# Eight of the 32 sign pieces of the ternary down weight, done in the first two feed-forward tiles

### What is the reference?

```python
def _weight_quant(w):
    scale = 1.0 / jnp.clip(jnp.mean(jnp.abs(w)), 1e-05)
    wq = jnp.clip(jnp.round(w * scale), -1.0, 1.0) / scale
    return w + jax.lax.stop_gradient(wq - w)
...
def _bitlinear(x, w):
    return jnp.einsum('bsi,oi->bso', _act_quant(x), _weight_quant(w))
gate = jax.nn.silu(_bitlinear(x, w_gate))
up = _bitlinear(x, w_up)
return _bitlinear(gate * up, w_down)
...
x = L0_attn_x                      # (4, 4096, 1024) float32
x = x + _layernorm(_L0_attn_ref(_layernorm(x, axis=-1), L0_attn_wqkv, L0_attn_wo), axis=-1)
x = x + _layernorm(_L0_ffn_ref(_layernorm(x, axis=-1), L0_ffn_w_gate, L0_ffn_w_up, L0_ffn_w_down), axis=-1)
```

### Which lines change?

The steps of the attention now hold 24 pieces, one every 16 steps. The other eight are loaded from the end of the attention on, into the two halves of `outb`, which is free until the third tile; ScalarE does one of their 16 sign passes behind each of the 16 Silus of tiles 0 and 1, GpSimd adds them between its small steps for the norms, and only the first down product waits for them, piece by piece.

```diff
--- before.py
+++ after.py
@@ -147,9 +147,10 @@
              for u in range(7)}
 SUM_STEP = {7 + 5 * k: k for k in range(NSUM)}
 SUM_LOAD = {9 + 5 * k: k + 1 for k in range(NSUM)}
-SIGN_LOW = {182 + 12 * k: k for k in range(32)}
-SIGN_HIGH = {187 + 12 * k: k for k in range(32)}
-SIGN_LOAD = {189 + 12 * k: k + 1 for k in range(31)}
+NSIGN = 24
+SIGN_LOW = {182 + 16 * k: k for k in range(NSIGN)}
+SIGN_HIGH = {187 + 16 * k: k for k in range(NSIGN)}
+SIGN_LOAD = {189 + 16 * k: k + 1 for k in range(NSIGN - 1)}
 LAST_FILL = next(x for x in range(NX) if EVENT_UPTO[x] == NE)
 OUT_STEP = LAST_FILL + 5
 FRONT_STEP = OUT_STEP + 2
@@ -312,6 +313,7 @@
     d_rb = sem("d_rb")
     d_w = [sem("d_w%d" % i) for i in range(2)]
     d_ws = sem("d_ws")
+    d_wl = [sem("d_wl0"), sem("d_wl1")]
     d_wo = sem("d_wo")
     d_ct = [sem("d_ct0"), sem("d_ct1")]
     d_xr = [sem("d_xr0"), sem("d_xr1")]
@@ -591,7 +593,7 @@
                 load_x1(0)
         store_tail(7)
         e.wait_ge(g_w, 64)
-        e.wait_ge(g_sg, 32)
+        e.wait_ge(g_sg, NSIGN)
         e.wait_ge(t_qk, NX)
         load_x1(1)
         for i in range(-1, 18):
@@ -779,9 +781,14 @@
             if j < 16:
                 e.wait_ge(v_mv1, j + 1)
                 rstd(mv1, rs1, g_r1)
+            if i in (0, 1):
+                add_signs(NSIGN + 4 * i)
             if j < 16:
                 e.wait_ge(v_mv2, j + 1)
                 rstd(mv2, rs2, g_r2)
+            if i in (0, 1):
+                for r in range(1, 4):
+                    add_signs(NSIGN + 4 * i + r)
             if 0 <= k < 16:
                 o = (k % 4) * 2
                 e.wait_ge(v_mv3, k + 1)
@@ -951,6 +958,33 @@
         evacuate(e, 63)
         e.activation(warm[:], cc[:, 0:1], AF.Silu)
 
+        def load_late(r):
+            e.dma_start(outb[:, (r % 2) * 1024:(r % 2 + 1) * 1024],
+                        w_in[2].ap().rearrange("(a p) f -> p a f",
+                                               p=128)[:, r, :]
+                        ).then_inc(d_wl[r % 2], 16)
+
+        def sign_late(r, high):
+            w = outb[:, (r % 2) * 1024:(r % 2 + 1) * 1024]
+            if high:
+                e.wait_ge(g_sg, r)
+                e.activation(sgn[:], w, AF.Sign, bias=cc[:, 3:4],
+                             scale=wscl[:, 2:3], saturate=False
+                             ).then_inc(s_hi, 1)
+                if r + 2 < 32:
+                    e.wait_ge(s_lo, r + 1)
+                    e.wait_ge(s_hi, r + 1)
+                    load_late(r + 2)
+            else:
+                e.wait_ge(d_wl[r % 2], 16 * ((r - NSIGN) // 2 + 1))
+                e.activation(wdS[:, r * 1024:(r + 1) * 1024], w, AF.Sign,
+                             bias=cc[:, 2:3], scale=wscl[:, 2:3],
+                             saturate=False).then_inc(s_lo, 1)
+
+        e.wait_ge(g_w, 64)
+        e.wait_ge(s_hi, NSIGN)
+        load_late(NSIGN)
+        load_late(NSIGN + 1)
         for i in range(16):
             e.wait_ge(v_sgu, i + 1)
             for c in range(8):
@@ -962,6 +996,8 @@
                              lp[:, pa * 512:(pa + 1) * 512], AF.Silu,
                              scale=sgu[:, (i % 2) * 2:(i % 2) * 2 + 1]
                              ).then_inc(s_silu, 1)
+                if x < 2 * (32 - NSIGN):
+                    sign_late(NSIGN + x // 2, x % 2 == 1)
             e.wait_ge(v_hsc, i + 1)
             for qh in range(4):
                 h = hbuf[:, qh * 1024:(qh + 1) * 1024]
@@ -1641,6 +1677,8 @@
                 e.wait_ge(v_dr, ti)
             for ni in range(2):
                 for ic in range(32):
+                    if ti == 0 and ni == 0 and ic >= NSIGN:
+                        e.wait_ge(g_sg, ic + 1)
                     ho = (ti % 2) * 4096 + ic * 128
                     i = e.matmul(
                         dp[:, ni * 512:(ni + 1) * 512], hqT[:, ho:ho + 128],
```

### Where does the old version spend its time?

The page is one execution under the profiler, slowest core; times in us unless marked ns, Lnnn a source line. Parts: engine busy times, 40 slices in busy tenths (PEclk is TensorE's granted clock), DMA queues, the critical chain, the costliest instruction groups (busy, mean ns, idle before and its releaser), DMA issues.

```text
span 2036.7 us, 43470 instructions; the slowest of 8 cores (2017.3 to 2036.7 us)
## 1 busy us (share of the span) xinstructions
PE 1837.8 (90%) x15317; PEld 997.4 (49%) x15364; DVE 1401.8 (69%) x1995; ACT 1006.7 (49%) x1162; POOL 838.6 (41%) x614
## 2 busy tenths in 40 slices
PE   4889999687897999899989987799999999999997
PEld 2344444454555666566656654344444444444443
DVE  6666767676686888888878868465556666655653
ACT  4256463476776777787777765322122222222221
POOL 4534543476574568777777767100000000000000
PEclk9999999899899999999999998899999999999999
DMA  8789885635435252524334252222322222232111
GB/s 267 217 248 289 260 232 166 178 108 154 137 122 160 60 149 74 151 85 134 108 114 107 81 118 82 52 47 59 66 52 57 63 52 53 68 71 54 37 37 52
DMA packets 186522, 235.38 MB, mean 116 GB/s; under 512 B 127294, under 2 KB 149438, under 8 KB 177982
## 3 DMA queue, kind: packets, MB, share of 16 engines
q1 hardware_dynamic: 162236, 129.83, 23.9%
q10 hardware_dynamic: 13824, 67.12, 10.4%
q0 software_dynamic: 10256, 35.66, 6.5%
HBM read 175.70 MB, written 33.78 MB: 103 GB/s over the span
## 4 chain that ended last, share of the span: by engine, by line
PE 66%; DMA 9%; DVE 8%; issue 5%; ACT 4%; DVEq 3%; ACTq 2%; POOLq 1%; POOL 1%; SPq 1%
PE lp L1631 22%; PE dp L1645 11%; PE mp L1465 6%; DVE pm L1128 5%; PE kqp L1376 5%; PE ob L1552 4%; PE st L1506 4%; PE vp L1394 3%; PE st L1517 3%; PE ob L1561 3%; PE cp L1576 2%; DMA wsg<-wdt 2%; DMA fold<-mt 2%; DMA den<-ev 1%; ACT pT L932 1%
## 5 line engine op out<-in xcount | busy, mean ns | idle before, releaser
L932 ACT ACTIVATE pT<-st 128x1024 bf16<-128x1024 f32 x512 | 504.1, 1022 | 243.0 <-PE st L1517 178.8
L1128 DVE TENSOR_REDUCE pm<-mp 128x2 f32<-128x1024 f32 (+2 forms) x376 | 430.2, 1144 | 94.5 <-PE mp L1465 56.7
L1465 PE MATMUL mp<-kS,qS 64*128 64x512 bf16 x1248 | 297.3, 356 | 64.2 <-DVE pm L1128 49.0
L1136 DVE TENSOR_REDUCE pm<-mp 128x1 f32<-128x512 f32 x376 | 256.4, 682 | 90.0 <-PE mp L1465 51.7
L1506 PE MATMUL st<-fold,steps_s 64*128 64x512 bf16 (+1 forms) x1152 | 247.9, 375 | 56.0 <-ACT pT L932 30.1
L961 ACT ACTIVATE sgb<-lp,pm 128x512 f32<-128x512 f32 x128 | 87.9, 687 | 424.4 <-PE lp L1631 424.4
L1631 PE MATMUL lp<-wgS,xqT 128*128 128x512 fp8e4 x1024 | 243.6, 381 | 13.2 <-DMA xqT<-xq_s 13.2
L772 POOL TENSOR_SCALAR pm<-pm 128x1 f32<-128x1 f32 x32 | 7.0, 218 | 587.2 <-DVE pm L1182 587.2
L1290 DVE SCALAR_TENSOR_TENSOR hbuf<-lp,pm,sgb 128x512 f32<-128x512 f32 x128 | 96.1, 751 | 220.3 <-PE lp L1631 216.1
L1517 PE MATMUL st<-qS,kS 64*128 64x256 bf16 (+1 forms) x2304 | 246.7, 268 | 0.0
L1631 PE MATMUL lp<-wuS,xqT 128*128 128x512 fp8e4 x1024 | 242.3, 379 | 0.0
(11 more groups left out here) (147 smaller groups left out, 2601.5 us busy)
## 6 DMA issues: line engine op xcount, KB each, us to landing
wsg<-wdt ACTq DMA_DIRECT2D x64, 512.0 KB, 4.1
xin<-x SPq DMA_DIRECT2D x32, 512.0 KB, 8.7
wab<-wgt ACTq DMA_DIRECT2D x16, 1024.0 KB, 9.2
wab<-wut ACTq DMA_DIRECT2D x16, 1024.0 KB, 7.3
wst<-wgt POOLq DMA_DIRECT2D x32, 512.0 KB, 5.2
wst<-wut POOLq DMA_DIRECT2D x32, 512.0 KB, 4.5
kt<-ro SPq DMA_DIRECT2D x32, 256.0 KB, 6.0
vt<-vst SPq DMA_DIRECT2D x8, 1024.0 KB, 10.1
```

Of the source, the lines that this page charges most:

```text
L932: e.activation(pT[:, pb:pb + 1024], st[:, pa:pa + 1024], AF.Exp, scale=0.125).then_inc(s_exp, 1)
L1128: e.reduce_max(bass.AP(pm, po, [[64, 128], [8, 2]]), bass.AP(mp, 0, [[1536, 128], [512, 2], [1, wid]]), axis=AX).then_inc(v_mx, 1)
L1136: e.reduce_max(pm[:, po:po + 1], src, axis=AX).then_inc(v_mx, 1)
L1465: i = e.matmul(buf[:, o:o + w], qS[b][lo:hi, s * 128:(s + 1) * 128], kS[b][lo:hi, ko:ko + w], start=(hf == 0 or half == 1), stop=(not tail ...
```

### How fast was the old version?

| what | before |
|---|---|
| time, median of 3 runs | 2158.75 us (2040.33 to 2185.99) |
| time of the profiled execution | 2038.28 us |
| its span, slowest core | 2036.7 us |
| PE, DVE, ACT, POOL busy | 90%, 69%, 49%, 41% |
| granted TensorE clock, mean of each core | 0.978 to 0.984 of full |

### Did it help?

About level: a run takes 0.47% more time than it did.

The change made the kernel slower by half a per cent: 1.0047 of the time before, 95% interval 1.003 to 1.0065. The median of 11 runs is 2050.27 us (2042.08 to 2151.79), that of the kernel before, in 11 runs, 2042.09 us (2034.58 to 2228.01). The profiled execution took 2049.14 us, the one before 2038.28 us. The highest times on both sides are runs in which the cores of one die had a lower granted clock; the ratio leaves them out.

The account below looks back on a forecast made before the run. TensorE was taken to bound both the attention (busy 91.24 of 100 us) and the feed-forward part (99.89). A 3 us attention gain and no feed-forward loss gave 2038.28 - 3 = 2035 us, range 2024 to 2178 us.

Parts of the forecast that it names:

- What bounds the attention: Attention: TensorE sets the pace, busy 91.24 of 100 us; its gaps are short and most are not ScalarE's.
- The gain of 3 us in the attention: Attention: 16 of 64 sign passes go; a quarter of 11.7 us exponential waits, 2.9 us, plus perhaps 1 us, taken as 3.
- Nothing lost in the feed-forward part: Feed-forward: 1.24 us passes fit ScalarE's 3.3 us idle before each Silu, additions fit GpSimd at 5% busy; cost 0.
- The way to a slower kernel: Feed-forward: passes behind Silus stall TensorE in each of 16 chunks, costing 20 us less the 3 gained; time 2055 us.
- The time and the range: Whole kernel: 2035 us, range 2024 to 2178; chances 0.05 faster by over 2%, 0.92 within 2%, 0.03 slower by over 2%.

### Why was the prediction wrong?

**What bounds the attention.** It was said that TensorE sets the pace in the attention, with short gaps of which most are not ScalarE's. That was right, and it should have led on: in a stage where TensorE is 91% busy and most of its waits are under a microsecond, one transfer that comes some microseconds late weighs as much as many of them. The other waits were read as a background that the change leaves alone.

**The gain of 3 us in the attention.** This is the step that failed. It priced the change by the number of sign passes: 16 of 64 go, and a quarter of TensorE's waits for exponentials with them. For moving the others it charged nothing. (Steps below are steps of the attention, timed by the starts of their exponentials, as means of the eight cores in the profiled execution.)

The gain itself did not come. TensorE's waits for exponentials in steps 182 to 560 fell only from 11.3 to 9.7 us. With the loads moved so that the two stalls below were gone on all cores but one, steps 182 to 560 took 585.3 us against 584.1 us before, and nothing was left of a gain. One reason is in the trace: these waits are not spread evenly over the passes. The longest on core 0 before the change, 4.1 of the 11.7 us, stands behind the pass of step 523, which ScalarE could not start because GpSimd had not yet added the piece before. A pass every 16 steps falls on step 523 just as one every 12 steps does, and ScalarE waited there 5.0 us before the change and 4.2 us with it. ScalarE on core 0 before, then on core 4 after the change, where TensorE's longest wait for an exponential was 6.5 us:

```profile
1197.04 1.24 ACT L917 ACTIVATE sgn<-wsg,cc,wscl 128x1024 fp8e4<-128x1024 f32 x1 [5.18 <-POOL wdS L736]
```

```profile
1209.46 1.24 ACT L924 ACTIVATE sgn<-wsg,cc,wscl 128x1024 fp8e4<-128x1024 f32 x1 [7.76 <-POOL wdS L738]
```

And other waits grew: those for the transposed maxima from 7.2 to 12.7 us, those for VectorE from 35.6 to 38.2 us, and all together from 55.7 to 63.5 us. The diff did not only remove passes, it moved every remaining pass, with its 512 KB load, from every 12th to every 16th step, and GpSimd's additions with them, which pace GpSimd's own 512 KB loads.

**The main cause.** Two collisions of loads with small transfers, one at step 230 and one at step 272, cost 3.5 and 3.2 us (steps 226 to 234 went from 12.1 to 15.6 us, steps 268 to 276 from 12.2 to 15.3 us). That is 6.7 of the 8.7 us by which the mean of the cores grew. In a second execution of the same attention they cost 4.5 and 1.5 us. At the first, ScalarE's load at step 221 came 0.7 to 1.7 us behind the store of the softmax denominators; their round trip through HBM to VectorE's reciprocal grew from 12.7 to 14.9 us, VectorE waited in order, TensorE behind it, and on six of the eight cores the clock then stood at 1.2 GHz for 3.4 us or more. With this load and the one at step 269 issued four steps later, nothing else changed, steps 226 to 234 took 11.9 us again and the kernel 1.0018 of the time before (0.9999 to 1.0038) instead of 1.0047 (1.003 to 1.0065). This load is not the only thing that can bring the stall: in two runs with it issued late, one core of sixteen still had it. At the second, GpSimd's load fell within 0.4 us of the DMA transpose of the row maxima, which the scores of step 272 wait for, on four cores (15.6 to 19.0 us for steps 268 to 276) and 1.1 to 2.7 us ahead of it on the other four (12.3 to 15.5 us). Beside the two later loads, holding GpSimd's load until the scores of step 271 were done brought steps 268 to 276 from 13.8 to 11.7 us, on all cores; in the time of the whole kernel (1.0016) this can't be told from the scatter. Of the growth in these stretches a part is the fallen clock: 6.4 us at half clock in steps 182 to 370, none before. Four score matmuls took 0.81 us there and 0.40 us at full clock, so, as an estimate, 6.4 us at half clock do the work of 3.2 us.

The Trainium skill says on the page "DMA: Bandwidth & Descriptors", section "Issuing engines are not separate DMA queues", that transfers started by the scalar, sync or gpsimd engine end up on the same 16 DMA engines and interleave. The trace agrees: with GpSimd's 512 KB load within 0.4 us of it, SyncE's transpose of the maxima landed 4.4 to 6.5 us after its issue, with the load held back 2.3 us after it.

**What the whole is worth with the old distance.** With the 24 pieces every 12 steps, and the eight late ones in the feed-forward part as in the change, the kernel took 2033.17 us, 0.9962 of the time before (0.994 to 0.9983). So taking pieces out of the attention can pay more than the 3 us that were forecast. The gain does not lie where the collisions were: 6.5 us of it lie in steps 370 to 560, which the change itself passed in 304.1 us against 304.5 us before. In that kernel the last pass of the attention comes at step 463 instead of 555, the one at step 523 is gone, and in steps 516 to 540 TensorE waited for no exponential (3.8 us before) and 0.6 instead of 2.8 us for the transposed maxima. That this made the gain fits the numbers, but was not separated from the missing loads and additions.

**Nothing lost in the feed-forward part.** It was said that ScalarE's passes and GpSimd's additions fit into idle time there. ScalarE's side of this held: the Silus of tile 0 follow each other at 3.45 us with the passes between them, as before, and ScalarE still idles 1.64 us before each (2.77 us before the change). On core 4 after the change:

```profile
1326.64 0.69 ACT L995 ACTIVATE sgb<-lp,pm 128x512 f32<-128x512 f32 x1 [1.64 <-PE lp L1667]
1327.23 1.23 ACT L971 ACTIVATE sgn<-outb,cc,wscl 128x1024 fp8e4<-128x1024 f32 x1
...
1330.10 0.69 ACT L995 ACTIVATE sgb<-lp,pm 128x512 f32<-128x512 f32 x1 [1.64 <-PE lp L1667]
```

That GpSimd's additions are free, for it is 5% busy, missed VectorE. The fourth addition held a scaling of 128 x 2 elements for 1.16 instead of 0.23 us, on the way to the activations of tile 1, the one place there where TensorE waits. With this addition moved into tile 1 TensorE's wait there went from 4.37 to 3.43 us. The part behind the attention grew by 1.8 us; 0.9 us is this, the rest was not explained, beyond 0.5 us in the gap ahead of the first Silu (17.6 to 18.1 us) and more time at half clock. On such holding, the Trainium skill states on the page "SBUF — State Buffer", section "SBUF: two separate sides", that GpSimd shares a pair of ports with those VectorE instructions that run in a two-port mode or read two inputs from SBUF, and that whichever starts first keeps it for its whole length. The trace agrees in the times, as the scaling ended 0.03 us behind the addition; in which mode the scaling ran it does not show.

**The way to a slower kernel.** The one that was named, TensorE stalling behind each pass in the feed-forward part for 20 us in all, did not occur. The real one was not among the named: the forecast had no sentence on when the loads are issued.

**The time and the range.** Forecast were 2035 us with a range of 2024 to 2178 us and 0.92 for a change within 2%; 2050.27 us lies in it and the change is within 2%. But the sign was wrong, 0.15% faster against 0.47% slower, and a range stretched to 2178 us for the scatter of single runs says little about the change.

### What carries over to other kernels?

When a diff changes a schedule, lay the issue times of all large transfers, before and after, beside those of the small transfers that an in-order engine waits for; one load issued four steps earlier made steps 226 to 234 take 15.6 and 16.5 us in two executions here, against 11.9 us. Measure a schedule change by step and core, with a ruler such as one instruction per step: two stretches of eight steps held most of a loss that the busy times of the engines did not show at all. Before pricing what an engine's work costs another one, find the places of the waits: dividing them evenly by the number of passes forecast a gain that did not come. And try another distance before giving up an idea: 12 steps instead of 16 turned 0.47% slower into 0.38% faster.

### What did the runs show of the hardware that had not been expected?

- Half a microsecond in the issue of a load made microseconds of wait. With GpSimd's 512 KB load within 0.4 us of the DMA transpose of the maxima, and ScalarE's load 6.9 us or more behind, the transpose took 4.4 to 6.5 us to land and steps 268 to 276 took 13.2 to 17.7 us; with GpSimd's load 1.8 us behind it, or 2.2 us or more ahead of it, the transpose took 2.3 to 2.4 us and the steps 11.7 us.
- ScalarE's 512 KB load 1.7 us ahead of the same transpose brought no stall where GpSimd's load came 0.8 us or more behind it (steps 268 to 276 in 11.7 us, on three cores).
- On core 0 after the change, a wait of TensorE of 3.5 us was followed by 3.4 us at 1.2 GHz, and one of 4.9 us by 6.8 us, in the middle of a stage that was otherwise at full clock. In the kernel before no core had any half clock in steps 182 to 370.
- An instruction of VectorE on 128 x 2 elements took 1.16 instead of 0.23 us under an addition of GpSimd on other data.
